# The experts' router and shift fold in four column quarters with transposes behind them

**Trace summary.** The page is one execution under the profiler, slowest core; times in us unless marked ns, Lnnn a source line. Parts: engine busy times, 40 slices in busy tenths (PEclk is TensorE's granted clock), DMA queues, the critical chain, the costliest instruction groups (busy, mean ns, idle before and its releaser), DMA issues. The chain is left out here.

```text
span 1745.9 us, 42264 instructions
## 1 busy us (share of the span) xinstructions
PE 1630.9 (93%) x16186; PEld 1343.3 (77%) x16186; DVE 959.9 (55%) x3256; ACT 891.5 (51%) x1358; POOL 700.0 (40%) x874
## 2 busy tenths in 40 slices
PE   6999989999759999999999999999999979999798
PEld 4767756666538988899999999999999956666577
DVE  4667646666756665454544445444445256665774
ACT  4767647767314434444444444444444447776463
POOL 3334333445343624437334373343453532321321
PEclk8999979999868999999999999999999989999688
DMA  4000000000020000010000100000000000000000
GB/s 163 3 3 3 3 13 14 8 8 2 1 85 1 1 1 0 1 56 1 2 0 1 67 2 1 0 1 2 1 1 0 1 13 14 14 0 2 7 19 25
DMA packets 18567, 23.52 MB, mean 13 GB/s; under 512 B 1632, under 2 KB 15328, under 8 KB 17376
## 3 DMA queue, kind: packets, MB, share of 16 engines
q1 hardware_dynamic: 18400, 21.21, 3.7%
HBM read 19.11 MB, written 2.10 MB: 12 GB/s over the span
## 5 line engine op out<-in xcount | busy, mean ns | idle before, releaser
L1237 ACT ACTIVATE moe_HT<-ps,moe_B 128x512 f32<-128x512 f32 x512 | 340.9, 692 | 369.8 <-PE ps L1154 369.1
L1167 PEld LDWEIGHTS ps<-moe_W,moe_HT 128*128 128x128 f32 x4096 | 476.4, 192 | 16.9 <-DVE moe_ACC L1332 7.6
L1167 PE MATMUL ps<-moe_W,moe_HT 128*128 128x128 f32 x4096 | 478.1, 275 | 5.5 <-DVE moe_ACC L1332 5.5
L1332 DVE SCALAR_TENSOR_TENSOR moe_ACC<-ps,moe_G,moe_ACC 128x128 f32<-128x128 f32 x384 | 107.8, 343 | 331.9 <-POOL moe_ACC L1413 200.5
L1403 POOL TENSOR_TENSOR moe_ACC<-Y,moe_SG 128x512 f32<-128x512 f32 x32 | 33.3, 1041 | 461.0 <-DVE moe_SG L1320 448.7
L1152 PE MATMUL ps<-moe_XH,moe_WH 128*128 128x512 f32 x512 | 215.4, 421 | 0.0
L1153 PE MATMUL ps<-moe_XH,moe_WL 128*128 128x512 f32 x512 | 203.5, 397 | 0.0
L1154 PE MATMUL ps<-moe_XL,moe_WH 128*128 128x512 f32 x512 | 203.2, 397 | 0.0
L718 DVE TENSOR_REDUCE negm_a<-ps 128x8 bf16<-128x1024 f32 x128 | 156.3, 1221 | 60.6 <-PE ps L366 56.5
L1413 POOL TENSOR_TENSOR moe_ACC<-moe_ACC,moe_TB 128x512 f32<-128x512 f32 x128 | 163.6, 1278 | 15.2 <-POOL moe_TB L1409 10.1
L627 ACT ACTIVATE PT_a<-ps 128x1024 f32<-128x1024 f32 x128 | 130.9, 1023 | 73.1 <-PE ps L408 69.8
(11 more groups left out here) (275 smaller groups left out, 3043.3 us busy)
## 6 DMA issues: line engine op xcount, KB each, us to landing
moe_W<-mw_d SPq DMA_DIRECT2D x6, 1024.0 KB, 5.9
CS<-ctx_d SPq DMA_DIRECT2D x16, 256.0 KB, 2.8
w_first<-mw_d SPq DMA_DIRECT2D x2, 1024.0 KB, 5.3
out_d<-last_O SPq DMA_DIRECT2D x8, 256.0 KB, 2.3
moe_B<-mb_d SPq DMA_DIRECT2D x4, 256.0 KB, 7.1
rows<-rows_d SPq DMA_DIRECT2D x1, 896.0 KB, 4.6
const<-const_d SPq DMA_DIRECT2D x1, 670.0 KB, 3.9
X<-x_d SPq DMA_DIRECT2D x2, 256.0 KB, 3.6
```

Source lines behind the costliest of these rows:

```text
L1167: ins = pe.matmul(YB[:, e % 2, b * P:(b + 1) * P], HT[:, e % 2, c, b * P:(b + 1) * P], W2[:, l % 2, e, c, :], start=c == 0, stop=c == FC - 1)
L1237: act.activation(HT[:, e % 2, c, :], HB[:, c, :], ACT.Gelu, bias=B1[:, j:j + 1])\
L1332: ins = dve.scalar_tensor_tensor(out=seq(Y, g, b) if e == E - 1 else ACC[:, par, b:b + 1, :], in0=YB[:, e % 2, b * P:(b + 1) * P].unsqueez ...
```

**Old kernel.**

| what | value |
|---|---|
| median of 3 runs | 1745.05 us (1738.95 to 1747.95) |
| profiled execution, its own time | 1747.72 us |
| its span in the profile | 1745.9 us |
| granted clock of TensorE, mean | 0.949 |
| PE busy | 1630.9 us (93%) |
| PEld busy | 1343.3 us (77%) |
| VectorE busy | 959.9 us (55%) |
| ScalarE busy | 891.5 us (51%) |
| GpSimd busy | 700.0 us (40%) |

**Computes.**

```python
x = x + _L0_xattn_ref(_layernorm(x), ctx, ...)
x = x + _L0_ffn_ref(_layernorm(x), ...)       # four times _moe_layer, E=4, H=128, F=512, K=2
x = x + _L1_xattn_ref(ctx, ctx, _layernorm(x), ...)
x = x + _L1_ffn_ref(_layernorm(x), ...)
...
def _moe_layer(x, rw, rb, g, b, w1, b1, w2, b2):
    logits = jnp.einsum('bsh,he->bse', x, rw) + rb
    probs = jax.nn.softmax(logits, axis=-1)
    vals, idx = jax.lax.top_k(probs, K)
    vals = vals / vals.sum(axis=-1, keepdims=True)
    mu = x.mean(axis=-1, keepdims=True)
    xc = x - mu
    xhat = xc * jax.lax.rsqrt((xc * xc).mean(axis=-1, keepdims=True) + EPS)
    xe = xhat[None] * g[:, None, None, :] + b[:, None, None, :]
    h = jax.nn.gelu(jnp.einsum('ebsh,ehf->ebsf', xe, w1) + b1[:, None, None, :], approximate=False)
    y = jnp.einsum('ebsf,efh->ebsh', h, w2) + b2[:, None, None, :]
    expert_out = x[None] + y
    comb = jnp.einsum('bsk,bske->bse', vals, jax.nn.one_hot(idx, E, dtype=x.dtype))
    return jnp.einsum('bse,ebsh->bsh', comb, expert_out)
```

**Change tried.** The router's weights become the stationary operand, padded from 4 to 32 columns, and the transposed tokens move through; the four sequences' logits go to four quarters of 32 partitions each. ScalarE copies the 128 x 128 result to `LT`, and one transpose brings the tokens back to the partitions. The fold is turned in the same way: 32 columns beginning at the expert's shift column are stationary, 512 weight columns move, each expert has a quarter, ScalarE copies 128 x 512 to `FT`, four transposes follow, and VectorE reads the first column of each quarter. The router now stands before the second down product and its transpose after it; the fold stands after the third down product of group 1 and its transposes after the fourth. Layer 0's fold comes before the first transposes.

```diff
             def router(l, g, par):
...
                 for b in range(GB):
-                    ins = pe.matmul(RB[:, b * E:(b + 1) * E], XF[:, par, b * P:(b + 1) * P], D.rw[:, l, :],
+                    ins = pe.matmul(RB[32 * b:32 * (b + 1), 0:P], D.rw[:, l, :], XF[:, par, b * P:(b + 1) * P],
                                     start=True, stop=True)
-                ins.then_inc(s.r_done, 1)
+                ins.then_inc(s.r_made, 1)
+
+            def turn_logits(l, g):
+
+                n = NG * l + g
+                pe.wait_ge(s.lt_ready, n + 1)
+                pe.transpose(RB[:, P:2 * P], LT[:, :], K.ident).then_inc(s.r_done, 1)
...
                 for e in range(E):
-                    for c in range(FC):
-                        ins = pe.matmul(fold_bank(l)[:, e * FC + c:e * FC + c + 1], W1[l % 2][:, e, c * P:(c + 1) * P],
-                                        D.shift[:, E * l + e:E * l + e + 1], start=True, stop=True)
+                    ins = pe.matmul(fold_bank(l)[32 * e:32 * (e + 1), :], D.shift[:, E * l + e:E * l + e + 32],
+                                    W1[l % 2][:, e, :], start=True, stop=True)
+                ins.then_inc(s.fold_made, 1)
+
+            def turn_fold(l):
+
+                pe.wait_ge(s.ft_ready, l + 1)
+                for c in range(FC):
+                    ins = pe.transpose(fold_bank(l)[:, c * P:(c + 1) * P], FT[:, c * P:(c + 1) * P], K.ident)
                 ins.then_inc(s.fold_done, 1)
...
+            fold(0)
             pe.wait_ge(s.fold_read, 1)
             transposes(0, 0, 0)
+            turn_fold(0)
             router(0, 0, 0)
-            fold(0)
+            turn_logits(0, 0)
             up(0, 0, 0, 0)
...
+                    if e == 1 and nxt:
+                        next_folded = l + 1 < NL and not (isinstance(g, int) and g < 2)
+                        pe.wait_ge(s.fold_read, 2 + l + next_folded)
+                        router(*nxt, 1 - par)
                     down(l, g, e)
                     if e == 0 and nxt:
                         transposes(*nxt, 1 - par)
                     if e == 1 and nxt:
-                        next_folded = l + 1 < NL and not (isinstance(g, int) and g < 2)
-                        pe.wait_ge(s.fold_read, 2 + l + next_folded)
-                        router(*nxt, 1 - par)
-                    if e == E - 1 and l + 1 < NL and isinstance(g, int) and g == 1:
+                        turn_logits(*nxt)
+                    if e == E - 2 and l + 1 < NL and isinstance(g, int) and g == 1:
                         pe.wait_ge(s.r_read, NG * l + g + 2)
                         fold(l + 1)
+                    if e == E - 1 and l + 1 < NL and isinstance(g, int) and g == 1:
+                        turn_fold(l + 1)
...
+            def logits_copy(l, g):
+                n = NG * l + g
+                act.wait_ge(s.r_made, n + 1)
+                if some(n):
+                    act.wait_ge(s.r_done, n)
+                act.activation(LT[:, :], RB[:, 0:P], ACT.Copy).then_inc(s.lt_ready, 1)
+
+            def fold_copy(l):
+                act.wait_ge(s.fold_made, l + 1)
+                if l:
+                    act.wait_ge(s.fold_done, l + 1)
+                act.activation(FT[:, :], fold_bank(l), ACT.Copy).then_inc(s.ft_ready, 1)
...
+            fold_copy(0)
             high(0, 0, 0)
+            logits_copy(0, 0)
...
                         high(*nxt, 1 - par)
+                    if e == 1 and nxt:
+                        logits_copy(*nxt)
                     if e == 2 and nxt:
                         tanh(*nxt)
+                    if e == E - 2 and l + 1 < NL and isinstance(g, int) and g == 1:
+                        fold_copy(l + 1)
```

More of the change, by code:

```diff
@@ L1057, in experts @@
         TB = sb("TB", [P, 2, GB, P], F32)
+        LT = sb("LT", [P, P], F32)
+        FT = sb("FT", [P, F], F32)
         G = sb("G", [P, 2, GB, E], F32)
@@ L1175, in fold @@
                 for e in range(E):
-                    for c in range(FC):
-                        ins = pe.matmul(fold_bank(l)[:, e * FC + c:e * FC + c + 1], W1[l % 2][:, e, c * P:(c + 1) * P],
-                                        D.shift[:, E * l + e:E * l + e + 1], start=True, stop=True)
+                    ins = pe.matmul(fold_bank(l)[32 * e:32 * (e + 1), :], D.shift[:, E * l + e:E * l + e + 32],
[5 more added lines that the diff above has]
+                    ins = pe.transpose(fold_bank(l)[:, c * P:(c + 1) * P], FT[:, c * P:(c + 1) * P], K.ident)
                 ins.then_inc(s.fold_done, 1)
-            pe.matmul(TP[:, 0:NL * E], K.ones, D.rw.rearrange("p l e -> p (l e)"), start=True, stop=True)\
+            pe.matmul(TP[:, 0:NL * E].rearrange("p (l e) -> p l e", l=NL), K.ones, D.rw[:, :, 0:E],
+                      start=True, stop=True)\
               .then_inc(s.fold_done, 1)
+            fold(0)
             pe.wait_ge(s.fold_read, 1)
             transposes(0, 0, 0)
+            turn_fold(0)
             router(0, 0, 0)
-            fold(0)
+            turn_logits(0, 0)
             up(0, 0, 0, 0)
@@ L1293, in gates @@
                     dve.wait_ge(s.logits, n)
-                dve.tensor_tensor(Ls[:, :, :], RB[:, 0:GB * E].rearrange("p (b e) -> p b e", b=GB),
+                dve.tensor_tensor(Ls[:, :, :], RB[:, P:2 * P].rearrange("p (b c) -> p b c", b=GB)[:, :, 0:E],
                                   sd[:, :].unsqueeze(2).to_broadcast([P, GB, E]), ALU.mult).then_inc(s.r_read, 1)
@@ L1341, in add_fold @@
                 k = slice(E * FC * l, E * FC * (l + 1))
-                dve.tensor_tensor(B1[:, k], fold_bank(l)[:, 0:E * FC], D.b1[:, k], ALU.add).then_inc(s.fold_read, 1)
+                turned = fold_bank(l).rearrange("p (c e m) -> p e c m", c=FC, e=E)[:, :, :, 0]
+                dve.tensor_tensor(B1[:, k].rearrange("p (e c) -> p e c", e=E), turned, D.b1[:, k].rearrange("p (e c) -> p e c", e=E),
+                                  ALU.add).then_inc(s.fold_read, 1)
             dve.wait_ge(s.fold_done, 1)
@@ L1757 @@
             "ys_ready y_turned yt_ready up relu down f_read f_summed f_scaled f_shifted f_added")
-MOE_SEMS = ("w_scaled w_high w_split fold_done fold_read x_transposed xh_ready xl_ready r_done r_read sd_ready "
+MOE_SEMS = ("fold_made ft_ready r_made lt_ready w_scaled w_high w_split fold_done fold_read x_transposed xh_ready xl_ready r_done r_read sd_ready "
             "mus_ready mu_ready logits select sel_logits sel_sum delta_ready th_ready th_read gate_ready "
@@ L1791, in build @@
         w1_first = sb("w1_first", [P, E0, FC0 * P])
-        mrw, mrb = sb("mrw", [P, NL, E0]), sb("mrb", [P, NL * E0])
+        mrw, mrb = sb("mrw", [P, NL, 32]), sb("mrb", [P, NL * E0])
         mcol = sb("mcol", [P, (2 + FC0) * NL * E0])
@@ L1872, in build @@
                 rw=mrw[:, :, :], rb=mrb,
-            gain=mcol[:, 0:NE], shift=mcol[:, NE:2 * NE], b1=mcol[:, 2 * NE:]), CS, A.ctx, sa.c_loaded, K)
+            gain=mcol[:, 0:NE], shift=mcol[:, NE:], b1=mcol[:, 2 * NE:]), CS, A.ctx, sa.c_loaded, K)
         with ExitStack() as tiles:
@@ L1944 @@
         "mw2": I["L0_ffn_w2"].reshape(NL, E0, FC0, P, P).transpose(3, 0, 1, 2, 4),
-        "mrw": I["L0_ffn_router_w"].transpose(1, 0, 2), "mrb": wide(I["L0_ffn_router_b"]), "mcol": mcol,
+        "mrw": np.concatenate([I["L0_ffn_router_w"].transpose(1, 0, 2),
+                               np.zeros((P, NL, 32 - E0), np.float32)], axis=2),
+         "mrb": wide(I["L0_ffn_router_b"]), "mcol": mcol,
         "mb2": wide(I["L0_ffn_b2"]).reshape(P, NL, E0, P),
```

**After the run.** Faster: a run takes 0.65% less time than it did.

The changed kernel takes 1731.12 us (median of 5 runs, 1727.37 to 1733.51) against 1745.05 us: 13.9 us less. The ratio estimated from the runs is 0.9935, interval 0.9917 to 0.9953; the two medians alone give 0.9920, inside that interval. Its span in the profile is 1729.3 us.

What follows compares the result with a forecast made beforehand. TensorE was taken to bound the experts stage, its savings coming off almost one for one: router 14 us, folds 5.5 and earlier start 2, given as about 21 us. Forecast 1725 us, range 1717 to 1736, against 1745.05 before.

Steps and rivals of the forecast that it cites:

- the direction: Whole kernel: faster by over 0.5% at 0.89, within 0.5% at 0.08, slower at 0.03.
- that TensorE is the limit in the later layers: Experts stage: TensorE sets the time, down products taking 455.9 us with 5.5 us idle before them.
- The quarter products: Router and fold: four products side by side in column quarters; the router's eight records about 0.33 us, the fold's eight 1.3 us.
- the forecast's 0.23 each: Router and fold, if quarters take turns: each product costs the down product's 0.23 us, router 1.08, fold 4.3 us.
- The rival, quarters that take turns and 1751 us: Router and fold: quarters run one after another, kernel slower at about 1751 us; chance of slower 0.03.
- ScalarE's copies and the router's earlier place: Experts stage: neither copy should hold TensorE up; the router's new place leaves about 1 us after its input is rounded.
- the router, 0.45 us a group, 14 us: Each group's router: 0.95 us replaced by products of 0.33 and a transpose of 0.15; 14 us over 32 groups.
- the fold, 1.8 us a layer: Fold: about 3.7 us replaced by records of 1.3 and transposes of 0.6; spares 5.5 us over three layers.
- that all of layer 0's savings come off the end: Experts stage, layer 0 included: what TensorE is spared comes off the end almost one for one.
- 2 us for an earlier start: Layer 0's fold moves into the wait for the first normalization; the first GELU can start about 2 us earlier.

**Why the time fell, and by less than forecast.**

**The main cause of the gain.** TensorE sets the time of the experts stage's later layers, and the change takes work and a slow clock off it there. Of the stage's 12.56 us, 7.0 us come from two of the three later folds (layers 2 and 3), about half of it the slow clock that used to follow them, and 5.7 us from 25 routers; the first seven of the 32 groups gave nothing. With the router changed and the old folds put back, the kernel took 1739.75 us, 0.9976 of before, against 0.9935 with both: about 7 us for all four folds (0.0041 of 1743 us, the time of before beside that run; 8.6 us by the two times) and 4 us for the router, in a kernel that also lost 1.8 us in the first group, where the old fold of layer 0 stands behind the router again (25.96 us against 24.20).

**Right: the direction, and that TensorE is the limit in the later layers.** The forecast was 1725 us, 1717 to 1736; it took 1731.12. The quarter products run side by side: twice as many cost only 0.20 us more a group, where four products in turn would cost 0.92 at the forecast's 0.23 each, and the sixteen records took 0.64 us, as sixteen in the attention do. The rival, quarters that take turns and 1751 us, is excluded. ScalarE's copies and the router's earlier place held TensorE up by 0.7 us in the whole stage (0.3 us of idle time before the router's products, 0.4 before its transposes).

**Mis-sized: the router, 0.45 us a group, 14 us.** It gave 0.23 us. The forecast priced the four quarter products at 0.33 us, half of a longer run, and left out its borders. The old router took 0.90 us out of a group; the new takes 0.67 (0.46 us more from the last up product to the down product, 0.21 from there to the next up product). Of that the transpose is 0.12 (from its weight load to the next one), so the run of quarter products takes 0.55 us in place of 0.33. Hardly any of it is the products: with the same four products parted into two pairs, so one more change from full-width products to quarters and back, a group grew by 0.53 us and the kernel took 1745.9 us, no better than before. A run of two products and one of four thus cost about the same, and only beyond that do products add time (0.20 us for four more). At both changes the next weights are not loaded ahead: the load path stood idle for 0.35 and 0.20 us. The Trainium skill, "TensorEngine Tiling (Array Packing)", section Key Properties, says that changing the tiling mode drains TensorE. The trace agrees, with 0.53 us for an added pair of changes.

**Mis-sized the other way: the fold, 1.8 us a layer.** In layers 2 and 3 it gave 3.5 us. The forecast counted the old fold's own 3.7 us against 1.9 for the new one, and that difference came (3.49 us against 1.65); it missed what stood behind the old fold, another 1.7 us: after 32 records that each moved a single column, TensorE's granted clock was 0.56 for 3.6 us, so mostly its lower level, 1.2 GHz, and the engine had been busy throughout; the next up products took 0.63 us where they take 0.39. With the new fold the clock stays at 1.00; with the old fold back and the new router kept it fell to 0.50 again.

**Failed: that all of layer 0's savings come off the end.** The forecast had each saving on TensorE come off the end, also in layer 0: 2 us for an earlier start, one fold and seven routers. There VectorE is waited for instead. The profile before showed it: the down products' 5.5 us of idle time, and 7.5 us before the transposes, which the forecast passed over, all lie in layer 0. The start came as forecast (the first GELU 1.9 us sooner behind the first transposes, the first group 1.7 us shorter) but was lost again by the end of the third group. The fold of layer 1, done in layer 0, had been nearly hidden: the wait behind it was only 0.18 us because TensorE spent its time on the fold and its slow clock while VectorE worked. In layer 0 VectorE normalizes a group twice between two combinations, which takes 13.9 us by itself and 19.7 us beside GpSimd's preparation of the next layer's weights (19.4 before the change). TensorE now arrives early, waits 5.06 us and then runs 32 records in 5.82 instead of 3.73 us. With that preparation spread over two groups the chain took 16.4 us, the wait 1.68 us, and the kernel 1726.46 us, 4.7 us less than the changed kernel (5.6 us by the ratios, 0.9903 against 0.9935, whose intervals just touch; in the profiles the stage is 4.3 us shorter). Groups 4 to 6, where no preparation runs, stay at 28.2 to 28.6 us in every kernel, because TensorE waits for VectorE's combination there too, 5.1 us in three waits in the changed kernel. The Trainium skill, "SBUF — State Buffer", section Who interferes with whom, has VectorE and GpSimd share a pair of ports by an exclusive lock. The trace agrees in that a VectorE operation of 0.17 us took 1.13 us while GpSimd prepared, and ended together with the GpSimd operation begun before it (at 580.7 us).

So that the time fell within the range is in part luck, because the errors had both signs. Against the forecast's sum (its terms add up to 21.5 us, not 21) there were 7 us too much for layer 0 (2 for the start, 1.8 for a fold and 3.2 for seven routers, where nothing came), 5.5 us too much for the 25 later routers, 3.4 us too little for the two later folds.

**Open.** How much of a fold's low clock falls into its own records varies (a group of layers 2 and 3 with an old fold took 33.16 us once, 31.58 and 31.80 elsewhere); no run was made on that. What remains of the first layer's gain with none of GpSimd's preparation beside VectorE was not run either.

**What to carry to other kernels.**

Price packed products with their borders: a short run of quarter products between full-width ones costs mostly its two changes of width (here 0.55 us for four products, 0.53 for an added run of two), so put all of it in one place. Look at the granted clock behind a run of one-column products (here 32 records, 3.5 us), not only at their own time. And before counting a saving once per repetition, check in each layer which engine is waited for: here the first layer was VectorE's.

**What the runs showed of the hardware.**

- An added change from 128x128 to 128x32 products and back in the middle of full-width work cost a group 0.53 us at the full clock. How much lay between mattered little at first: four records took 0.34 us to the next full-width product, eight 0.36 and sixteen 0.57.
- TensorE's clock fell to its lower level although it was busy for the whole fold: the busy share of the fold's 3.50 us was 3.50, and the granted clock behind it 0.56. Behind the eight four-column records of the old router it stayed at 1.00 (910.9 to 917.5 us).
- After 5.06 us of waiting the next 32 full-width records took 5.82 us in place of 3.73, at a granted clock of 0.63; after 1.68 us of waiting 3.84, at 1.00.
